# Way of the 16x16 blocks through DRAM in a gated-delta-rule decoder layer: longer runs per partition, and the zero quarter cleared by VectorE

## What was changed

The 16x16 blocks are still loaded by two DMAs into 64 partitions, but each partition now takes one run of 496 floats that begins at its block, with the 16 columns beside the block among them, into a `blk` with rows of 32. The inverses are stored by one DMA with 1 KB to a partition (a second one, for `T16`, is as before), and `u_scratch` holds the 16x16 blocks by themselves, without the zeros around them; the two DMAs that cleared it in step 0 are gone. `U` is loaded by eight DMAs a step in place of four, each with one 16x16 block of all 8 matrices. The upper right quarter of each 32x32, which the load of before wrote as zero, is now cleared by four VectorE memsets of 16 partitions by 8x16 in `right_sides` of steps 2 to 7.

```diff
@@ -94,6 +94,7 @@
     NBLK = T // BASE
     NBP = NBLK * HB
     Q = 32
+    RUN = BASE * Q - BASE
     NQ = T // Q
     INV = 2 * BASE
     NCONV, NPROJ = 4, 5
@@ -107,7 +108,7 @@
 
     a_dram = nc.dram_tensor("a_scratch", (NQ, HB, Q, Q), F32, kind="Internal").ap()
     t_dram = nc.dram_tensor("t_scratch", (NQ, HB, BASE, BASE), F32, kind="Internal").ap()
-    u_dram = nc.dram_tensor("u_scratch", (NQ, HB, Q, Q), F32, kind="Internal").ap()
+    u_dram = nc.dram_tensor("u_scratch", (2, NQ, HB, BASE, BASE), F32, kind="Internal").ap()
     eg_dram = nc.dram_tensor("eg_scratch", (HV, TOK), F32, kind="Internal").ap()
 
     with ExitStack() as c:
@@ -154,7 +155,7 @@
         U = both("U", [P, HB, T])
         T16 = both("T16", [P, HB, BASE])
         T64 = sb("T64", [P, HB, 2 * Q])
-        blk = sb("blk", [NBP, BASE, BASE])
+        blk = sb("blk", [NBP, BASE, Q])
         inv = sb("inv", [NBP, 2, BASE, BASE])
         prod = sb("prod", [NBP, BASE * BASE])
         eye = sb("eye", [NBP, BASE, BASE])
@@ -185,8 +186,8 @@
             [sem(f"{n}{p}") for p in range(2)] for n in ("kq_ready", "vz_ready", "wo_ready", "eg_ready"))
         blk_out, blk_in, inv_out, t_in, u_in = (sem(n) for n in "blk_out blk_in inv_out t_in u_in".split())
 
-        tails, consts, eg_opened, ones_done, zeroed, masked, halves, eye_done, diag_done, inv_step, wo_scaled = (
-            sem(n) for n in "tails consts eg_opened ones_done zeroed masked halves eye_done diag_done inv_step wo_scaled".split())
+        tails, consts, eg_opened, ones_done, zeroed, u_cleared, masked, halves, eye_done, diag_done, inv_step, wo_scaled = (
+            sem(n) for n in "tails consts eg_opened ones_done zeroed u_cleared masked halves eye_done diag_done inv_step wo_scaled".split())
 
         (xt_done, taps_turned, beta_done, a_done, sum_open, wsum_done, wt_done, proj_done, z1_proj, kk_done, kq_done, qt_done,
          vt_done, x_done, t_done, u_done, solved, o_done, xgt_done, outp_done) = (sem(n) for n in (
@@ -287,36 +288,33 @@
                 if f.it >= 1:
                     sp.wait_ge(inv_step, INV * f.it)
                 for i in range(2):
-                    half = slice(i * BASE, (i + 1) * BASE)
-                    sp.dma_start(blk[i * NQ * HB:(i + 1) * NQ * HB], a_dram[:, :, half, half].rearrange("q h s t -> (q h) s t")).then_inc(blk_in, 16)
+                    first = i * (BASE * Q + BASE)
+                    sp.dma_start(blk[i * NQ * HB:(i + 1) * NQ * HB].rearrange("p s t -> p (s t)")[:, 0:RUN],
+                                 a_dram.rearrange("q h s t -> (q h) (s t)")[:, first:first + RUN]).then_inc(blk_in, 16)
 
             def inverses_in(f):
 
                 if f.it == 0:
                     sp.wait_ge(zeroed, 5)
-                    for i in range(2):
-                        sp.dma_start(u_dram.rearrange("q h r c -> (q h) (r c)")[:, i * HB * 2 * Q:(i + 1) * HB * 2 * Q],
-                                     T64[0:NQ * HB].rearrange("p h n -> p (h n)")).then_inc(inv_out, 16)
-                sp.wait_ge(inv_out, 32 + 48 * f.it)
                 sp.wait_ge(inv_step, INV * (f.it + 1))
                 if f.it >= 1:
                     sp.wait_ge(t_in, 16 * NQ * f.it)
-                    sp.wait_ge(u_in, 16 * NQ * f.it)
+                    sp.wait_ge(u_in, 32 * NQ * f.it)
                 sp.dma_start(t_dram.rearrange("q h t j -> (q h) (t j)"),
                              inv[0:NQ * HB, 0].rearrange("p t j -> p (t j)")).then_inc(inv_out, 16)
-                for i in range(2):
-                    half = slice(i * BASE, (i + 1) * BASE)
-                    sp.dma_start(u_dram[:, :, half, half].rearrange("q h j t -> (q h) j t"),
-                                 inv[i * NQ * HB:(i + 1) * NQ * HB, 1]).then_inc(inv_out, 16)
-                sp.wait_ge(inv_out, 32 + 48 * (f.it + 1))
+                sp.dma_start(u_dram.rearrange("i q h j t -> (i q h) (j t)"),
+                             inv[:, 1].rearrange("p j t -> p (j t)")).then_inc(inv_out, 16)
+                sp.wait_ge(inv_out, 32 * (f.it + 1))
                 if f.it >= 2:
                     sp.wait_ge(x_done, 3 * (f.it - 1))
                     sp.wait_ge(solved, 2 * (f.it - 1))
                 for q in range(NQ):
                     sp.dma_start(T16[f.par][q * Q:q * Q + BASE], t_dram[q].rearrange("h t j -> t h j")).then_inc(t_in, 16)
-                for q in range(NQ):
-                    rows = slice(q * Q, (q + 1) * Q)
-                    sp.dma_start(U[f.par][rows, :, rows], u_dram[q].rearrange("h j t -> j h t")).then_inc(u_in, 16)
+                for i in range(2):
+                    for q in range(NQ):
+                        at = q * Q + i * BASE
+                        block_rows = slice(at, at + BASE)
+                        sp.dma_start(U[f.par][block_rows, :, block_rows], u_dram[i, q].rearrange("h j t -> j h t")).then_inc(u_in, 16)
 
             def load_feed_forward():
 
@@ -405,7 +403,7 @@
                 at = INV * f.it
                 Tb, Ub = inv[:, 0], inv[:, 1]
                 if f.it >= 1:
-                    pool.wait_ge(inv_out, 32 + 48 * f.it)
+                    pool.wait_ge(inv_out, 32 * f.it)
                 pool.tensor_tensor(Tb, eye[:], unit([NBP, BASE, BASE], NBP), ALU.mult).then_inc(inv_step, 1)
                 pool.wait_ge(blk_in, 32 * (f.it + 1))
                 for s in range(BASE - 1):
@@ -521,7 +519,9 @@
 
                 pe.wait_ge(xm_done, 3 * b.it + 1)
                 pe.wait_ge(halves, 2 * NQ)
-                pe.wait_ge(u_in, 16 * NQ * (b.it + 1))
+                pe.wait_ge(u_in, 32 * NQ * (b.it + 1))
+                if b.it >= 2:
+                    pe.wait_ge(u_cleared, b.it - 1)
                 if f is not None:
                     pe.wait_ge(qsq_done, f.it + 1)
                 else:
@@ -1020,6 +1020,9 @@
                 dve.wait_ge(rooted, f.it + 1)
                 if f.it >= 2:
                     dve.wait_ge(solved, 2 * (f.it - 1))
+                    for q in range(NQ):
+                        last = dve.memset(U[f.par][q * Q:q * Q + BASE, :, q * Q + BASE:(q + 1) * Q], 0.0)
+                    last.then_inc(u_cleared, 1)
                 for h in range(2):
                     dve.wait_ge(vt_done, 2 * f.it + h + 1)
                     dve.tensor_tensor(rhs[f.par][:, h * G:(h + 1) * G, :], bank[2 + h][:].rearrange("p (b t) -> p b t", b=G),
```

## The program it belongs to

```python
def step(S, xs):
    q_t, k_t, v_t, g_t, beta_t = xs
    S = S * jnp.exp(g_t)[..., None, None]
    pred = jnp.einsum('bhk,bhkv->bhv', k_t, S)
    delta = (v_t - pred) * beta_t[..., None]
    S = S + jnp.einsum('bhk,bhv->bhkv', k_t, delta)
    o_t = jnp.einsum('bhk,bhkv->bhv', q_t, S)
    return (S, o_t)
...
o = _gated_delta_rule(q, k, v, g, beta)      # 16 key heads, 32 value heads, 128 steps, K = V = 128
x = o * jax.nn.silu(zg)
x = x * jax.lax.rsqrt(jnp.mean(x * x, -1, keepdims=True) + EPS) * (1.0 + norm_weight)
return x.reshape(b_, t_, VALUE_DIM) @ W_out
```

## The kernel as it stood

| what | value |
|---|---|
| median of 2 runs | 334.57 us (332.73 to 336.41) |
| the profiled execution: its own time | 334.31 us |
| span of its slowest core (core 6); of all cores | 332.6 us; 316.4 to 332.6 us |
| TensorE matmul, weight load | 281.0 us (84%), 222.8 us (67%) |
| VectorE | 220.3 us (66%) |
| ScalarE, GpSimd | 168.4 us (51%), 114.4 us (34%) |
| DMA packets, of which under 512 B | 60074, 40800 |
| GpSimd waited for `blk`, 8 times | 94.5 us |
| issue to landing, median: `blk` load; `u_scratch` store; `U` load | 3.8; 1.9; 2.0 us |
| TensorE waited for `w_in` between 80 and 260 us, 3 times | 1.4 us |
| granted TensorE clock, mean of core 6 | 0.904 |

### Profiler output for the unedited kernel

How to read it: one execution, slowest core, us unless ns; L and a number is a source line. 1 busy time by engine, 2 the same in 40 slices (tenths; PEclk the granted TensorE clock), 3 DMA queues, 4 the chain that set the end, 5 groups by cost and what they waited for, 6 DMA issues and landing times. The chain is left out here.

```text
span 332.6 us, 8834 instructions; the slowest of 8 cores (316.4 to 332.6 us)
## 1 busy us (share of the span) xinstructions
PE 281.0 (84%) x3422; PEld 222.8 (67%) x3422; DVE 220.3 (66%) x572; ACT 168.4 (51%) x455; POOL 114.4 (34%) x301
## 2 busy tenths in 40 slices
PE   3943867569999999999999999699999988985473
PEld 1733545548878878887887778578878768873231
DVE  0287599648994997799299659924995252044673
ACT  1451579314861694487258437642693292234433
POOL 8022287055507533750644076057004800000000
PEclk9999799659999999999999999879999995697575
DMA  6228571192129126421912371273112010000000
GB/s 164 81 61 271 133 256 23 28 285 53 22 29 313 17 36 183 144 31 24 313 25 33 81 251 20 32 224 114 21 19 71 14 26 2 0 0 3 0 0 32
DMA packets 60074, 28.56 MB, mean 86 GB/s; under 512 B 40800, under 2 KB 55552, under 8 KB 60032
## 3 DMA queue, kind: packets, MB, share of 16 engines
q1 hardware_dynamic: 59440, 27.80, 31.2%
q10 hardware_dynamic: 592, 0.20, 0.3%
HBM read 25.72 MB, written 2.26 MB: 84 GB/s over the span
## 5 line engine op out<-in xcount | busy, mean ns | idle before, releaser
L975 DVE SCALAR_TENSOR_TENSOR conv<-bank,taps_w,conv 128x254 f32<-128x254 f32 (+2 forms) x192 | 77.1, 470 | 3.7 <-ACT conv L765 3.5
L462 PE MATMUL bank<-xT,w_in 128*128 128x256 f32 x256 | 65.8, 404 | 6.7 <-DMA w_in<-L_attn_W_qkvz 4.6
L417 POOL TENSOR_TENSOR prod<-blk,inv 64x15 f32<-64x15 f32 (+7 forms) x120 | 33.8, 282 | 103.3 <-DMA blk<-a_scratch 94.5
L462 PEld LDWEIGHTS bank<-xT,w_in 128*128 128x128 f32 x256 | 48.6, 199 | 15.8 <-DMA w_in<-L_attn_W_qkvz 5.1
L765 ACT ACTIVATE conv<-bank,taps_w 128x256 f32<-128x256 f32 x62 | 25.9, 468 | 43.2 <-PE bank L462 43.0
L467 PE MATMUL bank<-w_in,xT 128*128 128x512 f32 x64 | 34.4, 663 | 6.4 <-DVE conv L975 6.4
L419 POOL TENSOR_TENSOR inv<-inv,prod 64x15 f32<-64x15 f32 (+7 forms) x120 | 33.7, 281 | 9.4
L635 PE MATMUL bank<-wo,xgT 128*128 128x256 f32 x128 | 29.7, 385 | 0.3 <-ACT xgT L821 0.3
L778 ACT ACTIVATE mixed<-conv 128x512 f32<-128x512 f32 x32 | 20.0, 625 | 15.0 <-DVE conv L975 15.0
L635 PEld LDWEIGHTS bank<-wo,xgT 128*128 128x128 f32 x128 | 23.7, 190 | 3.7 <-ACT xgT L821 0.5
L1069 DVE TENSOR_SCALAR X<-bank 64x512 f32<-64x512 f32 x8 | 5.6, 694 | 28.3 <-PE bank L582 28.3
(11 more groups left out here) (191 smaller groups left out, 504.8 us busy)
## 6 DMA issues: line engine op xcount, KB each, us to landing
w_in<-L_attn_W_qkvz SPq DMA_DIRECT2D x16, 512.0 KB, 6.8
w_in<-L_attn_W_qkvz SPq DMA_DIRECT2D x16, 256.0 KB, 5.0
egb<-eg_scratch SPq DMA_DIRECT2D x16, 256.0 KB, 6.9
wo<-L_attn_W_out SPq DMA_DIRECT2D x8, 512.0 KB, 7.7
a_scratch<-AT SPq DMA_DIRECT2D x32, 32.0 KB, 1.8
U<-u_scratch SPq DMA_DIRECT2D x32, 32.0 KB, 2.0
w2s<-L_ffn_w SPq DMA_DIRECT2D x1, 704.0 KB, 9.2
w1s<-L_ffn_w SPq DMA_DIRECT2D x1, 640.0 KB, 7.6
```

The lines of the kernel that those rows point to most:

```text
L417: pool.tensor_tensor(pr, col, row, ALU.mult).then_inc(inv_step, 1)
L462: last = nc.tensor.matmul(bank[j % 2][:, i * TOK:(i + 1) * TOK], w_in[f.par][:, k, tile_of(j, i), :], xT[:, k, :], start=(k == 0), stop=(k ...
L975: dve.scalar_tensor_tensor(out=z[:, seqs, s:T], in0=y[:, seqs, 0:T - s], scalar=taps_w[:, TAPS - 1 - s, ch:ch + 1], in1=z[:, seqs, s:T], o ...
```

## Timing with the edit

Run time went up by 1.7%.

The changed kernel takes 342.16 us (median of 11 runs, 339.26 to 345.64), the kernel before beside it 337.41 us (median of 10, 332.73 to 354.15). The ratio is 1.0166, 95% interval 1.0103 to 1.0229: slower by 5.6 us (0.0166 times 337.4). The comparisons leave out executions in which the cores of one die were disturbed, which left one to three executions of most experiments and six cores of the block load's profile.

What follows compares the result with a forecast made beforehand. TensorE was taken as nearly always busy, VectorE as second limit. 334.6 us plus 2.0 for the memsets minus 1.4 for the weights' wait gave 335.2 us, 8 times in 10 between 331.5 and 339.5 us.

Steps and rivals of the forecast that it cites:

- the 334.6 us it started from: Time of the kernel before that the forecast's sum began with: 334.6 + 2.0 - 1.4 = 335.2 us.
- 0.33 us in each of 6 rounds, 2.0 us: VectorE's four memsets, on the path: about 0.55 us a round, less the part absorbed by a gap; 2.0 us in all.
- the gap of 0.22 us absorbs part: VectorE's one gap between the 64x64 product and the tile TensorE waits for; it cuts the memsets' 0.55 to 0.33 us.
- The load of `U`, said to land before TensorE wants it: Eight issues take 3.9 us; the last piece lands near 180 us, before TensorE wants it at 181.07 us; off the path.
- the prediction's remark that TensorE's waits name neither `T` nor `U`: In the rounds the change touches, TensorE idles 0.40 us for weights and 0.19 us for VectorE, never for those loads.
- The block load, at 2 us in place of 3.8 us: Longer runs shorten the load to perhaps 2 us; with one issue fewer, T and U start about 2.3 us earlier.
- The wait for the weights, of which 1.4 us were to be won: TensorE's wait for weights queued behind the block load: 0.40 us in one round, 1.4 us over three rounds, perhaps won.
- The strongest way to slower: Blocks land no earlier, U lands over 1 us late; with memsets, seven rounds give about 343 us; slower by over 2%: 0.09.

## Looking back

### Why the prediction was wrong

The prediction was 335.2 us and no change, 0.6 us above the 334.6 us it started from; the change made the kernel 1.66% slower (interval 1.03% to 2.29%), 342.16 us beside 337.41 us. Of the 7.0 us between 335.2 and 342.16 us, 2.8 us are the unchanged kernel, which took 337.41 us in ten runs and 334.57 us in the first two. The rest are two steps: the memsets were rightly put on the path but at too low a price, and the load of `U` was put off the path, where it was not.

The main cause is that TensorE waits longer ahead of one product, the first of the merge from 16x16 to 32x32 blocks, which comes eight times: 10.2 us in all in place of 4.4 us (mean over the cores), 5.9 us more beside a loss of 5.6 us. Two things end that wait. In the third to the seventh merge it is VectorE, whose full stretch the four memsets lengthen: TensorE waits 1.13 us in a steady round in place of 0.19 us, and 4.0 us more over the five. In the first and the eighth it is `U`, which now comes in eight DMAs in place of four: 0.9 us more in each.

Each was tried alone. With the memsets alone added to the kernel before, the steady rounds went from 29.36 to 30.3 us and the wait from 4.4 to 8.3 us; the one run took 340.15 us beside 336.9 us. With `U` in eight DMAs and the blocks loaded by longer runs, and no memset, the kernel was slower by 1.3% (0.90% to 1.69%), and the wait again 8.3 us. So both are causes, of about the same size, and the times do not say which is the larger.

**"0.33 us in each of 6 rounds, 2.0 us", the price of the memsets.** It was 0.94 us in a steady round and some 4 us in all, twice the forecast. That six times 0.94 us is the loss of 5.6 us is luck, as the seventh merge had waited 0.56 us already and gained only 0.35 us, and the eighth waits for `U`. Two things were off. Four memsets took 0.88 us and not 0.55: one is 0.165 us long, and they follow at 0.22 us (0.88 over 4) without overlap. The estimate lay between small instructions that overlap and 0.28 us for one of 128 elements, nearer to the first; the middle of the two would have been closer. The Trainium skill, VectorE: DVE Perf Modes, section "Two Vector instructions with no wait between them", has it that an instruction whose operand starts in another group of 32 partitions than the last one's begins only when the earlier ones are done. The four memsets start in four such groups and do not overlap, which agrees; no run here put them all in one.

**"the gap of 0.22 us absorbs part".** In the steady round it absorbed nothing. VectorE's scan, a long instruction, is followed by the output's multiplication, by part of the convolution and by a small instruction that makes `root_in`, and GpSimd does two long multiplications at the same time. From the end of the scan to the end of the small instruction it took 3.91 us before and 3.92 us after, and GpSimd's two ended 0.03 us ahead of it both times. When the gap ahead of the multiplication closed, the small instruction merely grew from 0.16 to 0.49 us. When GpSimd's scaling of `W_out` was put ahead of its diagonal tile, this instruction fell to 0.15 us and others were held instead (2.16 us for 4 elements). The Trainium skill, SBUF — State Buffer, section "Who interferes with whom", says that a VectorE instruction with two SBUF inputs contends with a GpSimd instruction that reads SBUF, that a tensor_scalar can do so too in a mode that uses both ports, and that the port pair is held for a whole instruction. By that rule, the trace agrees: the end times of the two engines' instructions were within 0.03 us of each other.

**The load of `U`, said to land before TensorE wants it and so to be off the path.** This is the step that was put at nothing. In a steady round it held: the last piece landed some 3.6 us ahead. In the first and the eighth merge it failed. Eight issues took 3.7 to 5.5 us of SyncE's queue, and four mostly 1.9 to 2.7 us. The eighth merge had no room even before: TensorE waits there 1.17 us in place of 0.24 us in the changed kernel, 1.57 us with the block load and the eight DMAs alone. The third merge waits for `U` too where no memset hides it (0.86 us in place of 0.19 us). The prediction took one steady round for all of them. In the first round of the kernel before TensorE, core 6, already waited for the same chain of transfers, in which `T` is loaded just ahead of `U`:

```profile
57.76 0.73 PE L516 MATMUL bank<-T,AT 32*32 32x16 f32 x64 [1.54 <-DMA T<-t_scratch]
```

So the prediction's remark that TensorE's waits name neither `T` nor `U` is not true of this round.

**The block load, at 2 us in place of 3.8 us.** The 3.8 us were those of one core; the others of the kernel before had 2.2 to 3.3 us. After the change they had 1.9 to 3.0 us. The estimate of 2 us was near, but the gain was some 0.3 us and not 1.8 us.

The costs of the memsets and of `U` do not add up, because both end in one wait, ahead of the same product; the later of the two sets it. That is why moving the memsets to where VectorE idles did not give all of the time back (ratio 1.0109, 0.9968 to 1.0249): the steady rounds were 29.36 us again, but the wait was still 7.5 us, 3.1 us above the kernel before, most of it in the first, the third and the eighth merge. A lower granted clock may have a share as well: 0.906 with the eight DMAs and the longer runs beside 0.915 of the kernel before on the same chip. Its share is open.

**The wait for the weights, of which 1.4 us were to be won.** Nothing was won: between 80 and 260 us TensorE waited 0.96 us for them before and 1.05 us after (mean over the cores). With the faster block load alone the ratio was 0.9964 (0.9890 to 1.0038), which neither shows nor rules out a gain of 1 us.

**The strongest way to slower** was that the blocks land no earlier and `U` comes late in seven rounds, with 343 us. The time came near it, but only in part by that way: the blocks did land a little earlier, the memsets cost nearly three times the forecast in a steady round, and `U` was late in the first and the last merge only. That 343 us was near is luck in part.

### What to carry to other kernels

Put small work of a nearly full engine where that engine waits, and not where its chain to the bottleneck is tight: the same four memsets cost 0.94 us of a steady round in one place and nothing in the other. An idle gap on such an engine is slack only if nothing else sets the end of what follows; compare end times across engines first, and count the issues of a DMA queue, not its packets, when the consumer is near. Read the first and the last round by themselves, as one steady round does not stand for them. After the first limit is removed look at the same wait again, since a second one may stand right behind it. Where a wait is put down to an engine that had ended earlier, look for the transfer that ends with it.

### What the runs showed of the hardware

A VectorE instruction on 4 elements per partition, SBUF to SBUF, took 2.16 us beside a GpSimd multiplication of 128x1024, and ended with it. A memset of 16 partitions by 128 elements took 0.165 us, and four in a row 0.85 us. A DMA of 8 to 32 KB mostly took SyncE 0.43 to 0.49 us to issue, at times up to 0.8 us (four in 3.1 us). The loads of `U` landed in 2.0 us with 32 KB and in 1.8 us with 8 KB: with a quarter of the size and twice the number, the time in the queue doubled and each piece came in hardly sooner. Three times TensorE idled for 1.6 to 2.3 us and its granted clock then was 0.50 for 4 to 7 us; four products that take 1.98 us at full clock took 3.78 us.
